# Where the table of the tiles' experts is made, and when Pool fills its zeros

## The edit

The product that turns the column `tile_q` into a row, and the seven small vector operations that make `tile_expert` and `ends` from it, move out of the routing block. Tensor now makes the row in the experts' block behind its first two turns of x, into the accumulator of the down product; vector makes the table there behind the first two low parts of x and ahead of the first gated product, with `y` as scratch. Each engine that reads the table waits for `table_done`. Pool fills `zeros` behind its 64 scatter issues and no longer ahead of them. `starts` and `tile_q` are allocated outside of the routing block.

```diff
-            pe.wait_ge(tiles_known, 1)
-            pe.matmul(ps_row[0:1, 0:P], tile_q[:], ident[:], start=True, stop=True).then_inc(counted, 1)
...
-            dve.sem_inc(tiles_known, 1)
-            dve.wait_ge(counted, 3)
-            dve.tensor_copy(row_q[:].rearrange("p j t -> p (j t)"), ps_row[0:1, 0:TILES_MAX + 2]).then_inc(did, 1)
-            dve.wait_ge(did, steps())
-            dve.scalar_tensor_tensor(two[:], row_q[:, :, 1], float(EBASE), row_q[:, :, 0], ALU.mult, ALU.add).then_inc(did, 1)
-            dve.wait_ge(did, steps())
-            dve.scalar_tensor_tensor(tile_expert[:], two[:, 1:], float(EBASE ** 2), two[:, :-1], ALU.mult, ALU.add).then_inc(did, 1)
-            dve.wait_ge(did, steps())
-            dve.tensor_copy(ends[:, 0:E + 1], starts[0:1, :]).then_inc(did, 1)
-            dve.wait_ge(did, steps())
-            dve.tensor_scalar(pairs_i[:, 0:1], ends[:, E:E + 1], 1, None, ALU.subtract).then_inc(did, 1)
-            dve.wait_ge(did, steps())
-            dve.tensor_scalar(ends[:, E + 1:E + 2], pairs_i[:, 0:1], 1, None, ALU.arith_shift_right).then_inc(did, 1)
-            dve.wait_ge(did, steps())
-            dve.tensor_scalar(ends[:, E + 2:E + 3], ends[:, E + 1:E + 2], -1, TILES_MAX // 2, ALU.mult, ALU.add).then_inc(did, 1)
...
+        row_q = y[0:1, 0:TILES_MAX + 2].rearrange("p (j t) -> p j t", t=2)
+        two = y[0:1, TILES_MAX + 2:TILES_MAX + 2 + TILES_MAX // 2 + 1]
...
-            pool.memset(zeros[:], 0.0).then_inc(zeroed, 1)
             pool.sem_inc(w_low, 2)
             for t in range(NT):
...
+            pool.memset(zeros[:], 0.0).then_inc(zeroed, 1)
+            pool.wait_ge(table_done, 1)
             last = last_pair(pool)
             unused = pool.value_load(ends[0:1, E + 2:E + 3], min_val=1, max_val=TILES_MAX // 2 + 1)
             pool.wait_ge(zeroed, 1)
...
             sp.wait_ge(sent, 16 * NT * TOPK)
+            sp.wait_ge(table_done, 1)
             last = last_pair(sp)
...
+            act.wait_ge(table_done, 1)
             for q in range(1, E):
...
             first_low(0)
+            def table():
+
+                steps = itertools.count(1).__next__
+                dve.wait_ge(row_made, 1)
+                dve.tensor_copy(y[0:1, 0:TILES_MAX + 2], ps_y[0:1, 0:TILES_MAX + 2]).then_inc(table_step, 1)
+                dve.wait_ge(table_step, steps())
+                dve.scalar_tensor_tensor(two, row_q[:, :, 1], float(EBASE), row_q[:, :, 0], ALU.mult, ALU.add).then_inc(table_step, 1)
+                dve.wait_ge(table_step, steps())
+                dve.scalar_tensor_tensor(tile_expert[:], two[:, 1:], float(EBASE ** 2), two[:, :-1], ALU.mult, ALU.add).then_inc(table_step, 1)
+                dve.wait_ge(table_step, steps())
+                dve.tensor_copy(ends[:, 0:E + 1], starts[0:1, :]).then_inc(table_step, 1)
+                dve.wait_ge(table_step, steps())
+                dve.tensor_scalar(pairs_i[:, 0:1], ends[:, E:E + 1], 1, None, ALU.subtract).then_inc(table_step, 1)
+                dve.wait_ge(table_step, steps())
+                dve.tensor_scalar(ends[:, E + 1:E + 2], pairs_i[:, 0:1], 1, None, ALU.arith_shift_right).then_inc(table_step, 1)
+                dve.wait_ge(table_step, steps())
+                dve.tensor_scalar(ends[:, E + 2:E + 3], ends[:, E + 1:E + 2], -1, TILES_MAX // 2, ALU.mult, ALU.add).then_inc(table_step, 1)
+                dve.wait_ge(table_step, steps())
+                dve.sem_inc(table_done, 1)
+
             x_part(0, 0)
             x_part(1, 1)
+            table()
             gated_product(0, 0)
             x_part(2, 0)
             first_low(1)
...
             turn_x(0, 0, 0)
             turn_x(1, 1, 0)
+            pe.matmul(ps_y[0:1, 0:P], tile_q[:], ident[:], start=True, stop=True).then_inc(row_made, 1)
             pe.wait_ge(w_first_low, 1)
             gate_up(0, 0, 0)
             turn_x(2, 0, 1)
...
             turn_x(3, 1, 1)
             turn_h(0, 0)
             pe.wait_ge(w_first_low, 2)
+            pe.wait_ge(table_done, 1)
             last = last_pair(pe)
```

More of the change, by code:

```diff
@@ L844, in _, with route @@
             back(NG - 1)
-def route(nc, ident, x1_all, logits, bias, xs_shared, slots, score, hot, tile_expert, ends, weights, bufs):
+def route(nc, x1_all, logits, bias, xs_shared, slots, score, hot, starts, tile_q, weights, bufs):
     with ExitStack() as ctx:
@@ L872, in route @@
         scan = [m.sb(f"scan{k}", [P, E]) for k in range(2)]
-        starts = m.sb("starts", [P, E + 1])
         under = m.sb("under", [P, E])
[L875 to L878, removed]
         ps_rank = m.ps("ps_rank", [P, NT, E])
         ps_number = m.ps("ps_number", [P, 4 * P])
-        ps_row = m.ps("ps_row", [P, 4 * P])
         bias_in, shared_out = m.sem("bias_in"), m.sem("shared_out")
@@ L892, in route @@
         magnitude, one_plus, softplus = m.sem("magnitude"), m.sem("one_plus"), m.sem("softplus")
-        chosen_done, tiles_known = m.sem("chosen_done"), m.sem("tiles_known")
+        chosen_done = m.sem("chosen_done")
         block = ctx.enter_context(nc.Block("route"))
@@ L1096, in __init__, with experts @@
         self.xt = m.sb("xt", [P, 2 * D])
-def experts(nc, weights, bufs, x1_all, slots, xs, ys, ident, tile_expert, ends):
+def experts(nc, weights, bufs, x1_all, slots, xs, ys, ident, starts, tile_q, tile_expert, ends):
     with ExitStack() as ctx:
@@ L1112, in experts @@
         zeros = m.sb("zeros_e", [P, 2, D])
+        pairs_i = m.sb("pairs_i", [1, 2], I32)
+        row_q = y[0:1, 0:TILES_MAX + 2].rearrange("p (j t) -> p j t", t=2)
+        two = y[0:1, TILES_MAX + 2:TILES_MAX + 2 + TILES_MAX // 2 + 1]
         ps_x = m.ps("ps_x", [P, 2 * D])
@@ L1122, in experts @@
         w_first_low = m.sem("w_first_low")
+        row_made, table_step, table_done = m.sem("row_made"), m.sem("table_step"), m.sem("table_done")
         sent = m.sem("sent")
@@ L1552, in build @@
             ends = m.sb("ends", [1, E + 3], I32)
+            starts = m.sb("starts", [P, E + 1])
+            tile_q = m.sb("tile_q", [P, 1])
             mix(nc, kept, x, ident, x1_all, logits)
@@ L1555, in build @@
             bufs = ExpertBuffers(Mem(nc, inner))
-            route(nc, ident, x1_all, logits, bias, xs[0:T, :], slots, score, hot, tile_expert, ends, weights, bufs)
-            experts(nc, weights, bufs, x1_all, slots, xs, ys, ident, tile_expert, ends)
+            route(nc, x1_all, logits, bias, xs[0:T, :], slots, score, hot, starts, tile_q, weights, bufs)
+            experts(nc, weights, bufs, x1_all, slots, xs, ys, ident, starts, tile_q, tile_expert, ends)
         combine(nc, x1_all, ys[0:T, :], ys, slots, score, hot, out)
```

## What the kernel has to compute

```python
logits = flat @ router_w.T                      # flat: 2048 x 512, 32 experts
scores = jnp.sqrt(jax.nn.softplus(logits))
_, idx = jax.lax.top_k(scores + expert_bias, K)  # K = 4
topv = jnp.take_along_axis(scores, idx, axis=1)
topv = topv / (topv.sum(axis=-1, keepdims=True) + 1e-20)
probs = jnp.zeros((T, E), flat.dtype).at[jnp.arange(T)[:, None], idx].set(topv)

def body(acc, xs):
    wg, wu, wd, p = xs
    return (acc + p[:, None] * _clamped_swiglu(flat, wg, wu, wd), None)
out, _ = jax.lax.scan(body, jnp.zeros_like(flat), (gate_w, up_w, down_w, probs.T))
out = out + _clamped_swiglu(flat, shared_gate_w, shared_up_w, shared_down_w)
```

## The kernel as it stood

| | us |
|---|---|
| median of 3 runs | 1264.31 (1261.78 to 1265.57) |
| profiled execution | 1264.69, its span 1263.0 |
| tensor busy | 1032.8 (82%) |
| vector busy | 637.2 (50%) |
| Pool busy | 526.0 (42%) |
| scalar busy | 500.5 (40%) |

### Its profile

One profiled execution on the slowest core, in us unless ns is written; L12 is line 12 of the kernel. 1 busy time (PEld: TensorE's weight loads), 2 busy tenths in 40 slices (PEclk: granted clock), 3 DMA queues, 4 the chain that ended last, 5 costly groups with the idle time before them and its releaser, 6 DMA issues. The chain is left out here.

```text
span 1263.0 us, 19742 instructions
## 1 busy us (share of the span) xinstructions
PE 1032.8 (82%) x5066; PEld 748.2 (59%) x5067; DVE 637.2 (50%) x1263; ACT 500.5 (40%) x934; POOL 526.0 (42%) x451
## 2 busy tenths in 40 slices
PE   6999769999999999899248949999999999996000
PEld 5777545554555455478136838787778778884000
DVE  3333275665666565167674414444443444444587
ACT  2121004554554544522322415556465555552111
POOL 4000103324434332332037774557575674432774
PEclk9999958999999999989658979999999999998555
DMA  9333472566666664440549885676676676433786
GB/s 320 115 115 116 145 190 73 155 172 164 170 172 172 173 165 128 133 159 1 224 151 358 309 308 202 230 264 240 225 256 208 251 261 253 156 112 114 228 299 223
DMA packets 105765, 243.36 MB, mean 193 GB/s; under 512 B 23792, under 2 KB 24048, under 8 KB 101488
## 3 DMA queue, kind: packets, MB, share of 16 engines
q1 hardware_dynamic: 89856, 157.29, 39.4%
q0 software_dynamic: 15856, 85.47, 19.2%
HBM read 140.59 MB, written 97.65 MB: 189 GB/s over the span
## 5 line engine op out<-in xcount | busy, mean ns | idle before, releaser
L1158 POOL TENSOR_TENSOR expert_w_lo<-w_raw,expert_w_hi 128x3072 fp32r<-128x3072 f32 x31 | 211.4, 6821 | 159.4 <-ACT expert_w_hi L1236 159.3
L566 DVE TENSOR_REDUCE mx<-ps_s 128x1 f32<-128x512 f32 (+3 forms) x384 | 197.0, 551 | 117.5 <-PE ps_s L589 90.2
L523 ACT ACTIVATE probs<-ps_st 128x512 f32<-128x512 f32 (+1 forms) x320 | 156.5, 551 | 179.3 <-PE ps_st L609 179.1
L105 PE MATMUL ps_gu<-expert_w_hi,xT_hi 128*128 (+1 forms) x384 | 153.2, 399 | 10.4 <-DVE xT_lo L1307 7.6
L464 POOL TENSOR_SCALAR_AFFINE_SELECT probs<-probs 128x256 f32<-128x256 f32 x128 | 51.0, 406 | 259.9 <-ACT probs L523 258.2
L589 PE MATMUL ps_s<-ks,qs 96*128 96x512 f32 (+3 forms) x384 | 143.2, 397 | 16.2 <-DVE mx L558 15.1
L1313 DVE TENSOR_SCALAR gu<-ps_gu 128x512 f32<-128x512 f32 x96 | 66.3, 690 | 176.0 <-PE ps_gu L105 176.0
L105 PE MATMUL ps_gu<-expert_w_hi,xT_lo 128*128 (+1 forms) x384 | 151.9, 396 | 0.0
L105 PE MATMUL ps_gu<-expert_w_lo,xT_hi 128*128 (+1 forms) x384 | 151.3, 394 | 0.0
L630 PE MATMUL ps_o<-probs,vs 128*64 128x512 f32 (+3 forms) x768 | 148.9, 510 | 0.0
L609 PE MATMUL ps_st<-qs,ks 97*128 97x512 f32 (+3 forms) x384 | 136.8, 394 | 1.3 <-ACT probs L523 1.3
(11 more groups left out here) (189 smaller groups left out, 1854.5 us busy)
## 6 DMA issues: line engine op xcount, KB each, us to landing
w_raw<-in_weights_dram POOLq DMA_DIRECT2D x30, 1536.0 KB, 7.0
xs<-zeros SPq DMA_DIRECT2D x32, 784.0 KB
xt<-xs SPq DMA_DIRECT2D x98, 256.0 KB, 2.8
ys<-y SPq DMA_DIRECT2D x96, 256.0 KB, 2.2
qs<-q_hi SPq DMA_DIRECT2D x64, 128.0 KB, 3.2
ks<-k_hi SPq DMA_DIRECT2D x64, 128.0 KB, 3.4
w_raw<-in_weights_dram SPq DMA_DIRECT2D x3, 1536.0 KB, 16.6
ys<-zeros_e POOLq DMA_DIRECT2D x9, 512.0 KB, 7.3
```

Source lines behind the costliest of these rows:

```text
L105: mm = pe.matmul(out, l, r, start=(first and n == 0), stop=(last and n == len(pairs) - 1))
L523: act.activation(probs[x][k % 3][:, lo:lo + n], ps_st[u % 3][:, 0:n], ACT.Exp).then_inc(exp_done, 1)
L566: dve.tensor_reduce(out, ps_s[n % 3][:, 0:w], AX.X, ALU.max).then_inc(s_taken, 1)
L1158: pool.tensor_tensor(w_lo[:, slot[q]], w_raw[q % RAW][:], f32(w_hi[:, slot[q]]), ALU.subtract).then_inc(w_low, 1)
```

## Timing with the edit

Faster: a run takes 0.54% less time than it did.

| | before | after |
|---|---|---|
| median, us | 1264.75 (1261.78 to 1265.57, 4 runs) | 1256.88 (1254.28 to 1257.82, 4 runs) |
| ratio, with 95% interval | | 0.9946 [0.9927, 0.9965] |
| span of the profiled execution, us | 1263.0 | 1256.2 |

The ratio is 6.8 us off 1264.75, with an interval from 4.4 to 9.2 us; the two medians are 7.9 us apart, which lies inside it.

The account below looks back on a forecast made before the run. The bound was taken to be the scatter, all of whose 64 issues must land before tile 16 loads. From 1264.3 us, 2.22 (table), 1.13 (memset) and 0.2 (lighter collision) came off: 1260.8 us, 8 in 10 between 1258.3 and 1263.4.

Parts of the forecast that it names:

- The experts' stage starts 2.22 us earlier: End of routing: with the table's tail gone, the block all engines wait for ends at 647.61, not 649.83.
- Pool's memset with its gap is 1.13 us ahead of the scatter: Head of Pool's issues: without memset and gap, 1.13 us comes off; with the table, the scatter ends 3.35 us earlier.
- Later stores of zeros may give back some tenths, up to 1 us: At tile 16's load, 7.19 us long: stores competing with it start later; 0.2 us was counted for the lighter collision.
- The lead is carried to the end: Behind tile 16: tensor is 90% busy or more in nearly every slice, so the lead won ahead of it stays.
- The memset delays the stores and Pool's first low half by 1.13 us: Behind the scatter: both come 1.13 us later against the scatter's end; tile 16 doesn't need that half.
- The feared loss: Later stores delay tile 16 or its successor, later low half stalls expert 2: 3.35 us eaten, 1 added, 1265.5 us; slower 0.04.

## Afterwards

### Why the prediction was wrong

The kernel got 6.8 us faster (interval 4.4 to 9.2), where 3.5 were forecast, and no single term makes the difference. The measured outcome has three causes of like size, as the traces show them: the table's move shortens routing's end by 2.2 us; the delay of the stores of zeros (they fill the unused rows at the list's end, and Pool now begins them behind a memset) brings the load of tile 16, the first routed tile, from 7.19 to 3.27 us, of which about 2 us last; and 192 bytes of address make tensor's products shorter, 2.1 us over a stretch of 73 tiles in which tensor is nearly always busy. The forecast had the first, 0.2 us for the second, nothing for the third, and 1.1 us for the memset's absence at the head, which brought nothing. With the buffers' old addresses the changed kernel was 3.7 us faster than before, close to the number forecast by luck, as it comes from another sum.

- **"The experts' stage starts 2.22 us earlier": right.** From vector's last kept operation of routing to tensor's first turn in the experts' stage (a turn is the group of products that transposes a tile of x) it took 1.49 us against 3.70. The moved operations stayed hidden: tensor's first gate product started 3.83 us behind its turn, before 3.84.
- **"Pool's memset with its gap is 1.13 us ahead of the scatter", so that without it the scatter ends so much earlier: wrong.** The second scatter issue stands 4.36 us behind tensor's first turn with the memset at the head and without it. The trace of before showed the memset end and the first issue start right behind it, which reads like a chain; but that first issue is long (3.71 us with the memset ahead of it, 3.93 without) and ends at the same time behind the stage's start either way. In the profiled executions the last issue came 2.1 us earlier and not the 3.35 that table and memset were to give together. A kernel with the memset at both places still had the short load of tile 16, 3.03 us.
- **"Later stores of zeros may give back some tenths, up to 1 us": mechanism right, size wrong.** The term was put at 0.2 us. With the memset alone moved the load took 3.07 us in place of 7.19, and the kernel was 1.9 us faster (0.4 to 3.4); with a second memset added there and the first kept it took 3.03 us, and the kernel was 0.8 us faster, not told from nothing. Part of the 4 us is given back within two tiles, in two ways. The granted clock was 0.50 at tile 16's turn and rose to 1.00 3.4 us behind it in the trace of before, 4.3 to 5.9 us behind it in the four traces with delayed stores: worth 0.6 to 1.2 us by the step to the next turn, with no shown tie to the stores. And in those four traces, in none of the others, tensor idles 0.3 to 1.4 us at the next tile. One such wait, of 0.32 us, is for the load of tile 17, which had fallen among the stores and took 8.3 us; for the rest the profile names Pool's low half in two traces and a low part of x in two, and the cause is not shown. Against the changed kernel with the memset alone put back, where the clock rose at nearly the same distance, the later stores are worth 3.6 us in the trace. With the stores moved to the stage's end the load took 2.68 us, tensor idled nowhere behind it, and the lead of 4.2 us was kept until the last tile; the stage's end then lost 3.3 of it. The Trainium skill, page "DMA: Bandwidth & Descriptors", section "Issuing engines are not separate DMA queues", says that transfers started by different engines run on the same 16 DMA engines and interleave; the traces agree, as a load issued by sync took 7.2 us behind stores that Pool had begun 3.3 us earlier and 3.3 us behind stores begun 1.2 us earlier.
- **"The lead is carried to the end": right, but the rate was not the old one.** A tile at which tensor waits for nothing takes 4.76 us in place of 4.79. The kernel before with nothing but an unused tile of 192 bytes ahead of the buffers has the stretch of 73 tiles in 361.15 us against 363.35, though in the timed runs it was only 0.9 us faster (interval: 2.5 faster to 0.8 slower); the changed kernel with the buffers back at their old addresses has 363.35. Over eight traces the three with the higher addresses lie between 361.15 and 361.37, the five with the old ones between 363.13 and 363.35. The diff shows two allocations moved ahead of the buffers; the forecast gave that no term.
- **"The memset delays the stores and Pool's first low half by 1.13 us": too small.** Behind the end of the last scatter issue the stores began 1.84 us later and the low half of the weights 2.9. The feared loss came only in small: tile 16 came 6.3 us earlier in the profiled execution, and behind it tensor idled 0.26 us, which the profile puts down to that low half.

What stays open: which buffer's address matters, and at what step; only this one shift was tried. Also open is what sets the moment at which tensor's clock rises behind the idle time. It makes single traces differ by more than a microsecond: the two kernels with higher addresses and early stores took 141.5 to 141.7 us from the first turn to the 21st copy of y, the one with old addresses and early stores 139.84, and a clock that rose 5.9 to 6.1 us behind tile 16's turn in place of 3.4, with loads of 7.8 us in place of 7.19, makes up this difference. That may also be why the unused tile alone gained so little in the timed runs, but their clock at this place is not recorded. And open is what held the stage's end when the stores were put last.

### What to carry to other kernels

Before a small operation ahead of a stream is priced by its own length, look at whether the stream's second or third issue would move; here the first issue absorbed it. Where a load on the critical path is issued among bulk stores that nobody waits for, a delay of about two microseconds in the stores can be worth as much again as the work that was moved (here about 2 us beside 2.2). Putting them last gained more at the load and lost it at the stage's end, so the end has to be read too. When a diff allocates ahead of large buffers, compare a steady stretch per tile in both traces first, and repeat the change with the addresses held, or the gain goes to the wrong cause. And where two traces are compared behind a long idle time of tensor, read the granted clock there first; here it was worth 1.3 us between kernels with the same code at that place.

### What the runs showed of the hardware that was not expected

- Three of six groups of tensor's products with the weights took 392, 392 and 395 ns with the buffers at their old addresses and 389, 389 and 392 ns with all of them 192 bytes higher (the other three 0 to 2 ns less), at a granted clock of 1.00; the time of 73 tiles followed the addresses in all eight traces.
- The first indirect issue of Pool in the stage took 3.7 to 3.9 us, the others mostly 0.96, and its end stood at the same distance behind tensor's first turn whether a memset of 0.95 us ran ahead of it or not (4.05 to 4.06 us in seven traces; 3.91 in the eighth, where that turn itself came 0.15 us later).
- A load of one tile took 2.68 us with no stores of zeros about, 3.0 to 3.3 with the first of them 1.2 us ahead, and 7.2 to 7.8 with the first of them 3.3 to 3.5 us ahead.
- Behind 12.4 to 18.3 us of idle time tensor's granted clock was 0.50 for another 3.4 to 6.1 us of work and then 1.00; the step from this tile's turn to the next took 6.42 to 7.69 us with it, and 4.76 to 4.79 us at 1.00.
- With nine stores issued late in Pool's program the stage ended after 3.6 us in which no engine and no DMA engine was busy, in place of 0.9.
